# Two rotated key blocks staged over the projection weights, and three reorderings at the end of attention and in the first expert chunk

## The chip, the cores and the metric

The kernel runs on one core of a Trainium2 chip. The metric is device time in microseconds (us) of one execution: median 1260.19 us of 3 runs (1258.43 to 1260.63). The profiled execution took 1260.13 us; its span in the trace is 1258.4 us, so 1.7 us lie around the span.

## The reference

One transformer layer on x of shape (2, 1024, 256): attention, then a mixture of experts, each with a layer norm ahead of it and one behind it.

```python
def attention(x):                       # 32 query heads, 8 key/value groups, 64 per head
    q, k, v = rope(x @ Wq), rope(x @ Wk), x @ Wv
    s = (q @ k.T + alibi) / 8
    s = where(causal, 30 * tanh(s / 30), -inf)
    return softmax(s) @ v @ Wo + bo

def experts(x):                         # 8 experts of 176, top 2, and a shared one of 704
    p = softmax(x @ router.T); keep the 2 best, renormalised
    out = sum_e p_e * (silu(x @ gate_e) * (x @ up_e)) @ down_e
    return out + sigmoid(x @ shared_gate) * shared_mlp(x)

x = x + ln(attention(ln(x)))
x = x + ln(experts(ln(x)))
```

## The kernel before

All of it is float32. A matrix product whose operands are split into a high part (rounded to the type fp32r) and a low part (the rest) takes three matmuls of TensorE: high by high, high by low, low by high (`three`). The code writes out the order of each engine by hand, and semaphores with constant or computed counts tie the engines together.

**Prologue (0 to about 73 us).** x is normalised and transposed (XTh, XTl), and ten projections are made (`PROJECTIONS`): number 0 to 3 and 6 to 9 are key blocks (two halves of the head groups by four blocks of 512 tokens), number 4 and 5 are queries of the first group of heads; the 16 value blocks lie between them. Each projection is rotated (rope): VectorE (DVE) makes the products and sums into EO, ScalarE (ACT) copies the high half to a staging buffer (`rotated`, L829), GpSimd (POOL) subtracts for the low half (`rotated_low`, L1042, which counts up `rope_done`), and the queue of SyncE (SP) stores key blocks to HBM (`store_keys`, L338). The staging buffer of block 6 is KS0 and that of block 7 is KS1, both laid over tiles that come into use later; all others use the halves of ST. ST also holds the rotated queries, which SP copies to QSa and QSb (`move_queries`). So blocks 8 and 9 have to wait until the queries of the first pass have been copied out of ST (`staging_free`, L836, returns `qs_in`), and DVE may write the next queries to ST only after the stores of 8 and 9 have landed (`last_k_stored`).

**Attention (73 to about 920 us).** A pass is one group of heads on one batch: 16 passes (n = 0 to 15), the first two and the last two written out, the others in a hardware loop. A pass has 20 units u (two halves p of 10). For a unit TensorE (PE) makes the scores (L575, L576), ACT the tanh (L889, `capped`) and the exp (L913, `exponential`), POOL masks the diagonal units with AFFINE_SELECT (L1061), POOL and DVE add up the row sums (L1070, L1324 to L1334), and PE multiplies by the values (L597, `context`). PE runs three to four units ahead with the scores. In each pass PE also projects the queries of the next pass in two halves, at units 0 and 4 (`queries`), and each half waits until the staging of the half before it is done (`pe.wait_ge(rope_done, i)`). DVE rotates those queries (`query_products`, `query_parts`).

**Last pass.** `last_pass` (DVE), and the blocks under `if last and b == B - 1` (ACT, POOL), put the norms of the first batch between the units: the new x of batch 0 is normalised by ACT in two calls of four token blocks (`new_x_normalised`, at u = 17 and 19), and POOL clears CT and makes the low halves of the first two tiles of expert weights (`expert_weights_low`, L1036) at `u == PU + 5`.

**First expert chunk (about 927 to 1035 us).** The hidden width of 2112 is cut into 17 tiles j. For each, PE makes gate and up (L460) and spreads the gates over the rows (`gates`, L717), ACT the silu (L974), DVE two products (L1524, L1526), ACT the high part Hh (L983), DVE the low part Hl (`hidden_low`, L1532), and PE the down product two tiles later (L730). From tile 7 on, all gates use one bank, so that `gates` of tile j waits for the products of tile j - 1 (`hid_done`). The norms, transposes and router of batch 1 lie between the tiles on each engine; ACT normalises its x at j = 5 and 6, four blocks each, and its four transposed pairs are read at j = 7 to 10. Three more chunks follow in a loop.

## Time and profile before

| | |
|---|---|
| median of 3 runs | 1260.19 us |
| profiled execution | 1260.13 us, span 1258.4 us |
| PE busy | 1196.9 us (95%) |
| DVE, ACT, POOL busy | 834.5, 768.7, 601.1 us |
| chain that ended last | PE 83%, DVE 5%, ACT 4%, issue 3%, POOL 3% |
| granted TensorE clock, mean | 0.986 |

Busy time is the time in which an engine runs an instruction; the chain follows the work back from the last instruction, at each step to what released it. PE stands nearly always in that chain, so time can be lost or won only where PE waits, or where it runs at the lower of its two clock levels (1.2 instead of 2.4 GHz). The 40 slices of the page show both: PE is below nine tenths in the first slice, in the fourth (94 to 126 us, where the clock is at 8 too), in the three from 881 to 975 us, and in the last.

```profile
PE   5998999999999999999999999999788999999996
PEclk9998999999999999999999999999999999999998
```

### The profile page before, as it was taken

To read this page: it belongs to the slowest core of one execution; us is meant where nothing else is said; L and a number is where in the kernel's file an instruction comes from. 1 tells how busy PE (TensorE), PEld (TensorE's weight loads), DVE (VectorE), ACT (ScalarE), POOL (GpSimd) and SP (SyncE) were. 2 spreads that over 40 slices of the span, in tenths; PEclk is the share of its full clock that TensorE was granted. 3 is DMA by queue.
4 is the path that set the end of the run, shared out by engine and by line. 5 is a ranking of instruction groups with operands and counts; after the bars stand their busy time and mean duration, and the time that the engine had idled before them with its cause. 6 is when DMAs were issued, how large, how long until landed. Compare 5 with 4: busy or idle time off the path is not lost.

```text
span 1258.4 us, 20883 instructions
## 1 busy us (share of the span) xinstructions
PE 1196.9 (95%) x6448; PEld 836.1 (66%) x6448; DVE 834.5 (66%) x1333; ACT 768.7 (61%) x992; POOL 601.1 (48%) x646
## 2 busy tenths in 40 slices
PE   5998999999999999999999999999788999999996
PEld 4764566666666666566665656666367878888885
DVE  7747678577685776857758577586867465454554
ACT  4465676676866767767677676777945534242333
POOL 2455665765756766567575675657613400000000
PEclk9998999999999999999999999999999999999998
DMA  4594332523415234252351423524102200000000
GB/s 163 229 291 114 94 84 60 144 51 93 98 48 138 50 92 110 51 123 50 92 125 46 113 63 80 134 48 122 39 34 75 77 1 18 1 17 0 0 17 17
DMA packets 56519, 100.68 MB, mean 80 GB/s; under 512 B 25449, under 2 KB 31977, under 8 KB 56073
## 3 DMA queue, kind: packets, MB, share of 16 engines
q1 hardware_dynamic: 56475, 100.14, 30.0%
q8 instruction: 23, 0.38, 0.1%
q14 instruction: 21, 0.17, 0.0%
HBM read 34.89 MB, written 14.81 MB: 39 GB/s over the span
## 4 chain that ended last, share of the span: by engine, by line
PE 83%; DVE 5%; ACT 4%; issue 3%; POOL 3%; DMA 1%; SPq 1%; ACTq 0%; POOLq 0%; DVEq 0%
PE PS L460 31%; PE PS L597 18%; PE PS L575 11%; PE PS L576 10%; PE PS L730 7%; PE PS L613 5%; ACT PR L913 1%; POOL sumf L1070 1%; ACT PR L889 1%; PE PS L717 1%; DVE yacc L1524 1%; POOL PR L1061 1%; DMA X<-in_x 1%; SPq L369 1%; DVE yacc L1526 1%
## 5 line engine op out<-in xcount | busy, mean ns | idle before, releaser
L889 ACT ACTIVATE PR<-PS 128x1024 f32<-128x1024 f32 (+1 forms) x320 | 300.0, 938 | 236.5 <-PE PS L576 235.6
L913 ACT ACTIVATE PR<-PR 128x1024 f32<-128x1024 f32 (+1 forms) x320 | 312.5, 977 | 0.0
L597 PE MATMUL PS<-PR,VS 128*64 128x512 f32 (+3 forms) x1536 | 283.3, 495 | 10.9 <-POOL PR L1061 10.7
L575 PE MATMUL PS<-QSa,KKa 128*128 128x512 f32 (+3 forms) x768 | 268.3, 361 | 6.5 <-ACT PR L889 6.5
L576 PE MATMUL PS<-QSb,KKb 68*128 68x512 f32 (+3 forms) x768 | 255.0, 348 | 0.0
L1061 POOL TENSOR_SCALAR_AFFINE_SELECT PR<-PR 128x256 f32<-128x256 f32 x256 | 119.3, 481 | 189.7 <-ACT PR L913 189.7
L597 PEld LDWEIGHTS PS<-PR,VS 128*64 128x64 f32 x1536 | 98.7, 137 | 160.2 <-issue 127.4
L575 PEld LDWEIGHTS PS<-QSa,KKa 128*128 128x128 f32 x768 | 146.5, 191 | 85.6 <-ACT PR L889 46.0
L460 PE MATMUL PS<-XTh,WF 128*128 (+1 forms) x528 | 179.6, 400 | 2.1 <-DVE yacc L1526 1.6
L1070 POOL TENSOR_TENSOR sumf<-sumf,PR 128x512 f32<-128x512 f32 x128 | 160.6, 1285 | 7.7 <-ACT PR L913 7.7
L576 PEld LDWEIGHTS PS<-QSb,KKb 68*128 68x128 f32 x768 | 146.7, 191 | 14.2
L1070 POOL TENSOR_TENSOR sumf<-PR 128x512 f32<-128x512 f32 x64 | 81.6, 1297 | 75.5 <-ACT PR L913 75.5
L460 PEld LDWEIGHTS PS<-XTh,WF 128*128 128x128 f32 x528 | 100.7, 191 | 24.1 <-issue 2.4
L983 ACT CAST Hh<-yacc 128x512 fp32r<-128x512 f32 (+1 forms) x68 | 42.2, 620 | 111.4 <-DVE yacc L1526 111.4
L1524 DVE TENSOR_TENSOR yacc<-PS,yacc 128x512 f32<-128x512 f32 (+1 forms) x68 | 46.9, 690 | 88.7 <-ACT yacc L974 88.6
L730 PE MATMUL PS<-WF,Hh 128*128 128x256 f32 (+1 forms) x544 | 102.0, 285 | 3.4 <-ACT Hh L983 2.6
L460 PE MATMUL PS<-XTl,WF 128*128 (+1 forms) x264 | 105.2, 398 | 0.0
L1345 DVE TENSOR_TENSOR yacc<-PS,yacc 128x1024 f32<-128x1024 f32 x29 | 35.5, 1224 | 98.9 <-PE PS L460 98.9
L730 PEld LDWEIGHTS PS<-WF,Hh 128*128 128x128 f32 (+1 forms) x544 | 89.1, 192 | 10.4 <-DVE CT L1428 3.1
L1282 DVE STREAM_TRANSPOSE EO<-PS 128x512 f32<-128x512 f32 x64 | 45.8, 716 | 61.1 <-PE PS L613 61.1
L974 ACT ACTIVATE yacc<-PS 128x512 f32<-128x512 f32 (+1 forms) x68 | 40.5, 596 | 69.9 <-PE PS L717 45.7
L1070 POOL TENSOR_TENSOR sum<-sum,PR 128x256 f32<-128x256 f32 x64 | 70.8, 1106 | 15.0 <-POOL PR L1061 9.4
(151 smaller groups left out, 2090.9 us busy)
## 6 DMA issues: line engine op xcount, KB each, us to landing
QSa<-ST SPq DMA_DIRECT2D x256, 128.0 KB, 2.4
QSb<-ST SPq DMA_DIRECT2D x128, 128.0 KB, 2.4
KKa<-ks_scratch SPq DMA_DIRECT2D x64, 128.0 KB
WFr<-in_wf SPq DMA_DIRECT2D x17, 384.0 KB, 3.1
ks_scratch<-ST SPq DMA_DIRECT2D x6, 1024.0 KB, 4.0
v_scratch<-V SPq DMA_DIRECT2D x2, 2048.0 KB, 7.3
KKb<-ks_scratch SPq DMA_DIRECT2D x32, 128.0 KB
VS<-v_scratch SPq DMA_DIRECT2D x16, 256.0 KB, 3.0
```

What stands on the lines that cost most here:

```text
L460: mm = pe.matmul(dst, a, b, start=first and i == 0, stop=last and i == len(terms) - 1, **kw)
L575: pe.matmul(dst, KKa[b][:, keys], QSa[:, 2 * p + hh, q], start=True, stop=False)
L576: mm = pe.matmul(dst, KKb[b][0:68, keys], QSb[0:68, 2 * p + hh, q], start=False, stop=True)
L597: mm = pe.matmul(CTX[s0 // CH][DH * hh:DH * (hh + 1), s0 % CH:s0 % CH + w], VS[b][:, t, :], PR[:, u % NP, col:col + w], start=v in CHUNK_S ...
L613: mm = pe.matmul(SUM[c][DH * hh:DH * (hh + 1), :], ones[:], acc[:, hh, :], start=True, stop=True, skip_group_check=True)
L730: mm = pe.matmul(dst, a[units(j), j % NH, tok], w_[units(j), j, w], start=j == 0 and i == 0 and t % 2 == 0, stop=j == NT - 1 and i == 2, s ...
L889: act.activation(PR[:, u % NP, 0:w], SC[:, u % 2, 0:w], ACT.Tanh, scale=1.0 / (CAP * DH ** 0.5)).then_inc(tanh_done, 1)
L913: act.activation(PR[:, u % NP, 0:w], PR[:, u % NP, 0:w], ACT.Exp, scale=CAP).then_inc(exp_done, 1)
L1061: done = pool.affine_select(out=spot, in_=spot, compare_op=ALU.is_ge, fill=0.0, base=0, pattern=[[0, 2], [1, P]], channel_multiplier=-1)
L1070: pool.tensor_tensor(out, a, b, ALU.add).then_inc(pool_summed, 1)
L1282: own.add(dve.transpose(TS, SUM[c]))
L1524: own.add(dve.tensor_tensor(h, up, sg[units(j), j % 2, :], ALU.mult))
```

## The change

1. Two new tiles, KS2 and KS3, are declared where CTh01 and its followers lie, which is where the projection weights Wh and Wl lay; blocks 8 and 9 are staged there, not in ST. ACT copies block 8 ahead of the first tanh and block 9 after the exp of unit 2, and both wait for all projections (`proj_done`) instead of `qs_in`. POOL makes the low half of block 8 ahead of the first mask. DVE no longer waits for `last_k_stored` ahead of its first query staging, but at the start of the second half (p = 1) of the first pass; its wait for `ks1_stored` moves behind the query products.
2. In the last pass POOL's clearing of CT and its two expert weight tiles move from behind unit 15 to behind the mask of unit 19.
3. In the first expert chunk ACT normalises the x of batch 1 in four calls of two blocks (j = 5 to 8). DVE makes `hidden_low` of tile 0 ahead of the statistics of the attention output, and reads the first gates ahead of the last `add_out`.

```diff
@@ -192,6 +192,10 @@
         sum0 = sb(att, "sum0", [P, 2, CH])
         sumf = sb(att, "sumf", [P, 2, CH])
         for p, k in ((1, 0), (0, 1), (1, 1), (0, 2), (1, 2)):
+            if (p, k) == (0, 1):
+                with ExitStack() as early:
+                    KS2 = sb(early, "KS2", [P, 4, CH], F32R)
+                    KS3 = sb(early, "KS3", [P, 4, CH], F32R)
             CTh[p, k] = sb(att, f"CTh{p}{k}", [P, TPC, P], F32R)
             CTl[p, k] = sb(att, f"CTl{p}{k}", [P, TPC, P], F32R)
         att.close()
@@ -298,7 +302,7 @@
         def staging(i):
 
             half = slice(CH * (i % 2), CH * (i % 2 + 1))
-            return KS0[:] if i == 6 else KS1[:] if i == 7 else ST[:, :, half]
+            return {6: KS0, 7: KS1, 8: KS2, 9: KS3}[i][:] if i >= 6 else ST[:, :, half]
 
         QT = 16 * 12
         M = 4 * B * G
@@ -804,10 +808,10 @@
                 act.wait_ge(var_ready, i + 1)
                 act.activation(std[:, t0:t0 + blocks], vareps[:, t0:t0 + blocks], ACT.Sqrt).then_inc(std_ready, 1)
 
-            def normalised(i, t0, src, dst, signal):
+            def normalised(i, t0, src, dst, signal, blocks=TPC):
 
                 act.wait_ge(ln_ready, i + 1)
-                for t in range(TPC):
+                for t in range(blocks):
                     b = t0 + t
                     act.activation(dst(t), src(t), ACT.Identity, bias=nbias[:, b:b + 1], scale=rstd[:, b:b + 1]
                                    ).then_inc(signal, 1)
@@ -839,7 +843,7 @@
                     return []
                 if i < 6:
                     return [(k_stored[i % 2], 16 * (i // 2))]
-                return [(qs_in[p], QT) for p in range(2)]
+                return [(proj_done, NPRE)]
 
             def x_normalised(i):
                 block_of = lambda t: X[:, TPC * i + t, :]
@@ -902,9 +906,9 @@
                     act.wait_ge(ks1_stored, 16)
                 act.copy(CX[:, c % 2, :], CTX[c % 2]).then_inc(ctx_read, 1)
 
-            def new_x_normalised(b, half):
-                t0 = HB * b + TPC * half
-                normalised(NX + 2 * b + 1, t0, lambda t: X2[:, t0 + t, :], lambda t: yacc[:, t0 + t, :], xn_ready)
+            def new_x_normalised(b, block, blocks):
+                t0 = HB * b + block
+                normalised(NX + 2 * b + 1, t0, lambda t: X2[:, t0 + t, :], lambda t: yacc[:, t0 + t, :], xn_ready, blocks)
 
             def exponential(n, u):
 
@@ -923,8 +927,8 @@
                         if u in CONTEXT_COPIED and not (u == 1 and first and b == 0):
                             context_copied(n, CONTEXT_COPIED[u])
                         exponential(n, u)
-                        if first and b == 0 and u in (3, 4):
-                            rotated(5 + u)
+                        if first and b == 0 and u == 2:
+                            rotated(9)
                         if last and b == B - 1:
                             if u == 8:
                                 roots(NX, 0, HB)
@@ -937,13 +941,14 @@
                             if u == 15:
                                 roots(NX + 1, 0, HB)
                             if u == 17:
-                                new_x_normalised(0, 0)
+                                new_x_normalised(0, 0, TPC)
                             if u == 18:
                                 for i in range(2):
                                     transposed(NB // 2 + i, SD[:, i, :])
                             if u == 19:
-                                new_x_normalised(0, 1)
-
+                                new_x_normalised(0, TPC, TPC)
+
+            rotated(8)
             capped(0, 0)
             body(0, first=True)
             with act.Fori(1, G - 1) as g:
@@ -989,8 +994,8 @@
                     hidden(NT * q + j, j, not first)
                     if first:
                         spare = PS[:, 5, :]
-                        if j in (5, 6):
-                            new_x_normalised(1, j - 5)
+                        if 5 <= j < 9:
+                            new_x_normalised(1, 2 * (j - 5), 2)
                         if 7 <= j < 11:
                             transposed(NB // 2 + HB // 2 + j - 7, spare)
                         if j in (11, 12):
@@ -1045,7 +1050,7 @@
                 pool.tensor_tensor(staging(i)[:, 2:4, :], EO[i % 2][:], staging(i)[:, 0:2, :].bitcast(F32), ALU.subtract
                                    ).then_inc(rope_done, 1)
 
-            for i in range(8):
+            for i in range(9):
                 rotated_low(i)
 
             def masked(n, u):
@@ -1111,7 +1116,6 @@
                         if v in (4, 5, 6):
                             full_sums(n, u)
                         if first and b == 0 and u == 2:
-                            rotated_low(8)
                             rotated_low(9)
                         if u == PU + 7 and b == 0:
                             if not isinstance(g, int) or g >= 1:
@@ -1127,7 +1131,7 @@
                                 for i in range(2):
                                     pool.wait_ge(qs_in[i], QT * B * G)
                                 pool.memset(SL[:].bitcast(F32), 0.0).then_inc(sel_zero, 1)
-                            if u == PU + 5:
+                            if u == PU + 9:
                                 pool.wait_ge(sel_ready, 1)
                                 pool.memset(CT[:].bitcast(F32), 0.0).then_inc(ct_zero, 1)
                                 expert_weights_low(0)
@@ -1465,16 +1469,17 @@
                         m = 4 * n + 2 * p
                         i = NPROJ + 2 * n + 2
                         before = not (first and b == 0 and p == 0)
+                        if first and b == 0 and p == 1:
+                            dve.wait_ge(last_k_stored, 16 * 3)
                         if before:
                             inverse_sums(m - 1, 1)
                             normalise(n - (p == 0), 1 - p, b if p == 1 else 1 - b)
-                        else:
-                            dve.wait_ge(rope_done, NPRE)
-                            dve.wait_ge(ks1_stored, 16)
                         if p == 0:
-                            query_products(i, 0, [(rope_done, i)])
-                            query_parts(0, [(qs_in[k], QT * (n + 1)) for k in range(2)]
-                                        + ([(last_k_stored, 16 * 3)] if first and b == 0 else []))
+                            query_products(i, 0, [(rope_done, i if before else NPRE - 1)])
+                            if not before:
+                                dve.wait_ge(rope_done, NPRE)
+                                dve.wait_ge(ks1_stored, 16)
+                            query_parts(0, [(qs_in[k], QT * (n + 1)) for k in range(2)])
                         if p == 1 and not (first and b == 0):
                             add_out(n - 1, 1 - b, 1)
                         inverse_sums(m, 0)
@@ -1510,8 +1515,8 @@
             router_read(0, PS[:, 2, :])
             two_best(0)
             weigh(0)
+            gates_read(0, 0, PS[:, 5, :])
             add_out(B * G - 1, 1, 1)
-            gates_read(0, 0, PS[:, 5, :])
 
             def hidden(n, j, gate_bank, started):
 
@@ -1541,6 +1546,7 @@
                     if j == 1:
                         gates_read(0, 1, SD[:, 1, :])
                     if j == 0:
+                        hidden_low(j, j, False)
                         for half in range(2):
                             attention_blocks(1, half)
                         variances(1)
@@ -1561,7 +1567,8 @@
                         weigh(1)
                     if j in (15, 16):
                         gates_read(1, j - 15, spare)
-                    hidden_low(j, j, False)
+                    if j > 0:
+                        hidden_low(j, j, False)
 
             def chunk(q):
                 for j in range(NT):
```

Where the instructions stand. On ACT, from the last key copy of the prologue to the third and fourth units of attention (KS, ST: staging; PR: probabilities), before:

```order
L827 COPY V<-PS 128x512 [waits v_psum] x2
L889 ACT_TABLE_LOAD [waits v_stored0]
L889 ACTIVATE PR<-PS 128x1024 [waits qk_done]
L889 ACTIVATE PR<-PS 128x1024 [waits v_stored0,qk_done]
L913 ACTIVATE PR<-PR 128x1024 [waits tanh_done]
L889 ACTIVATE PR<-PS 128x512 [waits v_stored0,qk_done]
L913 ACTIVATE PR<-PR 128x1024 [waits tanh_done]
L889 ACTIVATE PR<-PS 128x1024 [waits v_stored0,qk_done]
L913 ACTIVATE PR<-PR 128x512 [waits tanh_done]
L889 ACTIVATE PR<-PS 128x1024 [waits v_stored1,qk_done]
L913 ACTIVATE PR<-PR 128x1024 [waits tanh_done]
L834 CAST ST<-EO 128x2x512 [waits qs_in1,qs_in0,eo_ready]
```

and now:

```order
L831 COPY V<-PS 128x512 [waits v_psum] x2
L838 CAST KS<-EO 128x1024 [waits proj_done,eo_ready]
L893 ACT_TABLE_LOAD [waits v_stored0]
L893 ACTIVATE PR<-PS 128x1024 [waits qk_done]
L893 ACTIVATE PR<-PS 128x1024 [waits v_stored0,qk_done]
L917 ACTIVATE PR<-PR 128x1024 [waits tanh_done]
L893 ACTIVATE PR<-PS 128x512 [waits v_stored0,qk_done]
L917 ACTIVATE PR<-PR 128x1024 [waits tanh_done]
L893 ACTIVATE PR<-PS 128x1024 [waits v_stored0,qk_done]
L917 ACTIVATE PR<-PR 128x512 [waits tanh_done]
L838 CAST KS<-EO 128x1024 [waits proj_done,eo_ready]
```

The copy of block 8 stands ahead of the table load and the first tanh, that of block 9 two units earlier than block 8 stood, and neither waits for `qs_in`. On DVE, at the first staging of queries, before:

```order
L1229 TENSOR_TENSOR EO<-PS,CS 128x1024 [waits proj_done,ks1_stored,rope_done,bo_in]
L1231 TENSOR_TENSOR PS<-PS,CS 128x1024 [waits dve_step]
L1237 TENSOR_TENSOR PS<-EO,PS 128x512 [waits dve_step]
L1238 TENSOR_TENSOR PS<-EO,PS 128x512
L1242 CAST ST<-PS 128x2x512 [waits qs_in1,last_k_stored,qs_in0,dve_step]
L1246 TENSOR_TENSOR ST<-PS,ST 128x2x512 [waits dve_step]
```

and now:

```order
L1233 TENSOR_TENSOR EO<-PS,CS 128x1024 [waits rope_done,proj_done,bo_in]
L1235 TENSOR_TENSOR PS<-PS,CS 128x1024 [waits dve_step]
L1241 TENSOR_TENSOR PS<-EO,PS 128x512 [waits dve_step,ks1_stored,rope_done]
L1242 TENSOR_TENSOR PS<-EO,PS 128x512
L1246 CAST ST<-PS 128x2x512 [waits qs_in1,qs_in0,dve_step]
L1250 TENSOR_TENSOR ST<-PS,ST 128x2x512 [waits dve_step]
```

The wait for `last_k_stored` is gone from the copy to ST, and `ks1_stored` is waited for two instructions later. On POOL, at the end of the last pass (L1061 or L1066: masks; sumf: row sums; WF: expert weights), before:

```order
L1070 TENSOR_TENSOR sumf<-sumf,PR 128x512 [waits pool_summed,exp_done]
L1070 TENSOR_TENSOR sumf<-sumf,PR 128x512 [waits pool_summed]
L1132 MEMSET CT 128x2048 [waits sel_ready]
L1036 TENSOR_TENSOR WF<-WFr,WF 128x768 [waits wfh_ready] x2
L1070 TENSOR_TENSOR sumf<-sumf,PR 128x512 [waits pool_summed,exp_done]
L1070 TENSOR_TENSOR sumf<-sumf,PR 128x512 [waits pool_summed]
L1061 AFFINE_SELECT PR<-PR 128x2x128 [waits exp_done] x2
L1061 AFFINE_SELECT PR<-PR 128x2x128
L1061 AFFINE_SELECT PR<-PR 128x2x128 [waits exp_done]
```

and now:

```order
L1075 TENSOR_TENSOR sumf<-sumf,PR 128x512 [waits pool_summed,exp_done]
L1075 TENSOR_TENSOR sumf<-sumf,PR 128x512 [waits pool_summed]
L1075 TENSOR_TENSOR sumf<-sumf,PR 128x512 [waits pool_summed,exp_done]
L1075 TENSOR_TENSOR sumf<-sumf,PR 128x512 [waits pool_summed]
L1066 AFFINE_SELECT PR<-PR 128x2x128 [waits exp_done] x2
L1066 AFFINE_SELECT PR<-PR 128x2x128
L1066 AFFINE_SELECT PR<-PR 128x2x128 [waits exp_done]
L1136 MEMSET CT 128x2048 [waits sel_ready]
L1041 TENSOR_TENSOR WF<-WFr,WF 128x768 [waits wfh_ready] x2
```

The memset and the weight subtractions stood ahead of the last two row sums and of all the masks of units 17 to 19, and stand behind them now.

## Rows read from the trace of the kernel before

**Rows 1.** waits of PE, whole span: who waited, for what, total us, times, longest

```profile
PE PS L597 <- POOL PR L1061: 10.7, 9, 4.7
...
PE PS L460 <- DVE ST L1246: 5.9, 1, 5.9
...
PE PS L717 <- DVE yacc L1526: 1.8, 1, 1.8
```

**Rows 2.** waits of PE between 136 and 870 us

```profile
PE PS L597 <- POOL PR L1061: 3.5, 6, 0.6
```

**Rows 3.** timeline, PE, 64 to 140 us: start, us, instruction, idle before

```profile
93.26 1.89 PE L597 MATMUL PS<-PR,VS 128*64 128x512 f32 x8
101.08 0.79 PE L460 MATMUL PS<-XTh,WQh 128*128 128x512 f32 x1 [5.94 <-DVE ST L1246]
...
131.34 1.98 PE L597 MATMUL PS<-PR,VS 128*64 128x512 f32 x4 [1.88 <-POOL PR L1061]
```

**Rows 4.** busy time, clock, DMA share and GB/s in four stretches

```profile
84.00:96.00 12.00, 8.92 (x42) 4.59 (x40) 3.29 (x4) 9.06 (x10) 8.98 (x6) 1.00 0.99 362
101.00:108.00 7.00, 6.92 (x20) 5.58 (x20) 6.20 (x10) 0.56 (x2) 0.00 (x0) 0.55 0.50 135
131.00:136.00 5.00, 4.66 (x18) 2.78 (x20) 2.77 (x3) 0.76 (x1) 4.04 (x6) 0.66 0.90 206
973.00:978.00 5.00, 5.00 (x24) 4.46 (x24) 2.05 (x3) 3.58 (x7) 1.83 (x1) 0.66 0.29 79
```

**Rows 5.** timeline, DVE, 64 to 140 us

```profile
92.64 1.23 DVE L1229 TENSOR_TENSOR EO<-PS,CS 128x1024 f32<-128x1024 f32 x1 [15.08 <-POOL ST L1045]
...
98.54 1.22 DVE L1242 CAST ST<-PS 128x1024 fp32r<-128x1024 f32 x1 [2.08 <-DMA ks_scratch<-ST]
99.80 1.22 DVE L1246 TENSOR_TENSOR ST<-PS,ST 128x1024 fp32r<-128x1024 f32 x1
```

**Rows 6.** timeline, ACT, 64 to 140 us

```profile
71.49 1.28 ACT L889 ACT_TABLE_LOAD   x1
74.61 2.13 ACT L889 ACTIVATE PR<-PS 128x1024 f32<-128x1024 f32 x2 [1.83 <-PE PS L576]
...
86.22 1.04 ACT L834 CAST ST<-EO 128x1024 fp32r<-128x1024 f32 x1 [3.81 <-DMA QSb<-ST]
...
91.32 0.59 ACT L903 COPY CX<-PS 128x512 f32<-128x512 f32 x1 [0.33 <-DMA ks_scratch<-KS]
```

**Rows 7.** DMA issues in flight from 84.5 to 91 us, median us to landing

```profile
ks_scratch<-KS SPq DMA_DIRECT2D x1, 1024.0 KB, 7.5
```

**Rows 8.** timeline, SP's queue, 64 to 140 us

```profile
83.12 1.42 SPq L343 DMA_DIRECT2D ks_scratch<-KS  x2
```

**Rows 9.** timeline, POOL, 876 to 1020 us

```profile
904.99 1.80 POOL L1132 MEMSET CT<- 128x2048 f32 x1
906.75 3.59 POOL L1036 TENSOR_TENSOR WF<-WFr,WF 128x768 fp32r<-128x768 f32 x2
910.29 2.50 POOL L1070 TENSOR_TENSOR sumf<-sumf,PR 128x512 f32<-128x512 f32 x2
912.74 0.42 POOL L1061 TENSOR_SCALAR_AFFINE_SELECT PR<-PR 128x256 f32<-128x256 f32 x1
```

**Rows 10.** timeline, ACT, 876 to 1020 us

```profile
906.33 1.05 ACT L913 ACTIVATE PR<-PR 128x1024 f32<-128x1024 f32 x1
...
910.40 2.08 ACT L812 ACTIVATE yacc<-X,nbias,rstd 128x256 f32<-128x256 f32 x4 [1.16 <-DVE nbias L1180]
...
967.99 2.07 ACT L812 ACTIVATE yacc<-X,nbias,rstd 128x256 f32<-128x256 f32 x4
```

**Rows 11.** timeline, DVE, 903 to 975 us

```profile
906.85 1.75 DVE L1178 TENSOR_TENSOR rstd<-rstd,newton 128x8 f32<-128x8 f32 x1
...
944.71 0.68 DVE L1532 TENSOR_TENSOR Hl<-yacc,Hh 128x512 fp32r<-128x512 f32 x1
```

**Rows 12.** timeline, PE, 954 to 990 us

```profile
972.78 0.50 PE L717 MATMUL PS<-CT,SL 128*128 128x512 f32 x1 [1.77 <-DVE yacc L1526]
```

## The prediction

> **What bounds the kernel now.** I read the waits of TensorE (PE) over the whole span first, since PE stands in nearly all of the chain. The reader is to see how short that list is: 10.7 us on masks that POOL makes, 5.9 us in one piece on DVE's low half of the staged queries (L1246), 1.8 us in one piece on DVE's product in the first expert chunk [rows 1]. In the loop of attention, 136 to 870 us, PE waits 3.5 us in all [rows 2]: a lead won ahead of the loop is carried through it, as there is no slack there that could absorb it. What can be won lies at two ends, around 100 us and from 905 to 978 us. Then I read the timelines there, engine by engine, and last the granted clock, because PE runs at the lower level (1.2 GHz) for some us behind its longer waits: 0.55 of full speed over 101 to 108 us, 0.66 over 131 to 136 and over 973 to 978 [rows 4].
>
> Around 100 us the chain runs so. ACT may copy key block 8 to ST only once the queries have left it, at 86.22 [rows 6]. Block 9 follows, POOL makes both low halves, DVE gets free at 92.64 [rows 5]. It rotates its queries, then waits again until the stores of blocks 8 and 9 have landed, at 98.54, copies, and subtracts until 101.0. PE, which had started its last values at 93.26, waits 5.94 us for that and starts the second half of the queries at 101.08 [rows 3], at the low clock.
>
> **The change, part 1: key blocks 8 and 9 in a room of their own.**
> - *ACT's start.* Block 8 is copied ahead of the table load (1.28 us) and the first tanh. Its sums are ready near 73.7, the copy takes about 1.0, so the load ends at 73.7 + 1.0 + 1.3 = 76.0 instead of lying in a gap, and the tanh starts 1.4 us later than at 74.61 [rows 6]. PE stands still for some 2 us near 77 and may fall to the low clock for 3 us. This is covered: ACT waits at 91.32 anyway for the store of block 7 (`ks1_stored`), and until there it has six tanh, four exps and a copy of 1024 columns, some 1.0 us each (2.13 for two [rows 6]), and two operations of half the width: 12 us from 76.0, and up to 1.5 for the scores behind PE's projection, so it is through by about 89.5. PE, with 2 us lost and up to 2 more at the low clock, is by about 91.5. Without that cover it would cost 1.4 us.
> - *DVE.* ACT's copy of block 9 ends near 82.7. The two copies and two subtractions took 92.5 - 86.2 = 6.3 us when both were serial; POOL, which now has only one left behind its first sums, is through at about 88.3. The products of the queries need PE's projection, done near 85.5, and take 2.5 us, so they are over before the next wait, `ks1_stored` at 91.3. From there two sums (1.3), the copy (1.22) and the subtraction (1.22) [rows 5] give 91.35 + 3.75 = 95.1.
> - *PE.* Its values of units 4 and 5 hang on the same `ks1_stored` through ACT's copy of CX at 91.32, and end at about 94.9 as now. The projection starts at 95.2 instead of 101.08: **5.9 us**. The wait of 0.3 us leaves the clock up, which gives back 7.0 x (1 - 0.55) = 3.1 us [rows 4]: **3.1 us**. Together 9.0.
> - *What is late next.* DVE, which idled some 0.6 us for PE here, now comes only 7 to 8 us earlier to the row sums of the first half, so PE may wait 0.7 us there; it then stands 1.1 instead of 1.88 us before the value product at 131.34 [rows 3], since POOL's chain leads up to that and is 9 us earlier as a whole. If so the clock stays up behind it. 5 x (1 - 0.66) = 1.7 us can be had; POOL's masks of units 18 and 19, behind the split of WO, take about half of it back. I take **0.8**, between 0 and 1.7.
> - *SP.* The stores of 8 and 9 are issued earlier but the DMA engines were at 0.99 of their time from 84 to 96 us [rows 4], so `last_k_stored` comes at best 2 us earlier. DVE's new wait for it at the half is then some 3 us in the past, and the keys of batch 1 are loaded some 15 us before PE wants them. Cost 0.
>
> Block 7's store was issued at about 83.8, in the pair at 83.12 [rows 8], and landed 7.5 us later [rows 7], with block 6 ahead of it. At 362 GB/s or more [rows 4] 1 MB takes up to 2.9 us. Block 8 now goes on the queue right behind it. The whole term of 9.0 hangs on block 7 not landing later: if the two share the engines, it lands up to 2.9 us later.
>
> The Trainium skill (DMA: Bandwidth & Descriptors, Queues, rings and completion order) says that each DMA engine takes the descriptors of a ring in order, but that a later one may finish its write ahead of an earlier one, and that completion is not first in, first out for an issuing engine. By the first half of that the term is 9.0, by the second it could shrink by the 2.9.
>
> **Part 2: POOL behind the last mask.** Now POOL runs the memset (1.80) and two subtractions (3.59) from 904.99, then the row sums of unit 16 (2.50 from 910.29), then the mask of unit 17 at 912.74 [rows 9]; PE waits 4.7 us for it, its longest [rows 1]. The exp of unit 16 is ready at 907.4 [rows 10]. So the sums can start there and the mask ends at 907.4 + 2.5 + 0.45 = 910.4 instead of 913.15: 2.8 us earlier. A second gain lies beside it: DVE's small operations of the norm take 1.75 us each where POOL subtracts (906.85) [rows 11] and ACT waits 1.16 us for the result until 910.40 [rows 10]. With POOL idle from 905.05 to 907.4 they should end by 906.7, and ACT would go on right behind its exp, at 909.2. This makes the exps of 18 and 19 some 1.2 and over 2.8 us earlier, so that they do not eat the first gain. What could: the low clock, which now starts at 913 and would still be down, and the moved work, which now lies beside DVE's last row sums. Its own consumers are far: the first expert tile is wanted near 924, and it ends at about 921. I take **2.8 us**, between 1.2 and 3.6. If the moved 5.4 us stretched the DVE work beside it one for one, the term would be -2.6.
>
> **Part 3: first expert chunk.** Four norm blocks stand on the path at 967.99 (2.07 us) ahead of the silu whose product PE waits for at 972.78 [rows 10, 12]. Two go behind: **1.0 us**. The remaining wait of PE, 1.77 - 1.0, leaves the clock up: 5 x (1 - 0.66) = **1.7 us** [rows 4], between 0 and 1.7. In tiles 7 and 8 ACT has 1.0 us more each: **-0.4**, between 0 and -1.0. `hidden_low` of tile 0 (0.68 us at 944.71 [rows 11]) moves ahead of the statistics, where it must wait for ACT's Hh, about 0.7 us: **-0.7**; now it is hidden behind the statistics. The gates read ahead of `add_out` give ACT's first silu 0.3 us, as its table load ends just then: **+0.2**. Sum 1.8.
>
> **Sum.** 9.0 + 0.8 + 2.8 + 1.8 = 14.4 us. Against the profiled execution, 1260.13 (which stands 0.06 below the median), this is 1245.7 us.
>
> **The rivals.**
> - *A: block 7 lands late.* The engines share between blocks 7 and 8. For it: both are ready to go while the engines are full [rows 4]. Against it: 7.5 us for the second of two stores, with 1 MB per 2.5 to 2.9 us, looks like one behind the other. 1245.7 + 2.9 = 1248.6 us.
> - *B: POOL's work only moves its cost.* It falls on DVE's last sums and transposes, and the term of part 2 is 0; the clock in part 3 stays low too. 1245.7 + 2.8 + 1.7 = 1250.2 us.
> - *C: part 1 does not do what it says.* Another wait holds the staging of the first queries until 98 us or later. What speaks for it is that `last_k_stored`, `ks1_stored`, `rope_done` and `qs_in` all end within 15 us there. Parts 2 and 3 alone: 1260.1 - 4.6 = 1255.5 us.
> - *D: slower.* The loop of attention. Entered in another phase, DVE's and POOL's row sums fall on each other more often, POOL's masks come late, and PE waits in each of about 30 half passes. The price of a wait is the mean of those there are, 10.7 / 9 = 1.2 us [rows 1]: 30 x 1.2 = 36 us, less the 3.5 there now [rows 2], gives 1245.7 + 32.5 = 1278 us. It decides from (14.4 + 3.5) / 30 = 0.6 us for a half pass. Six such waits in the loop, 0.6 us each, speak for it; against it, that PE sets the phase in each pass and is never starved long.
>
> **How the numbers follow.** Forecast 0.62, with its own range of 1243 to 1248. A 0.13, B 0.12, C 0.06, D 0.03; 0.04 are left for a loss of several of these together that ends near no change. The range: down to 1242.5 (the upper ends of part 1's clock and part 2, and of ACT's 0.4, 2.1 us together, and some more for DVE), up to 1251.5, past A and B; C, D and the rest are left out. A measurement of this kernel can tell about 0.2%, 2.5 us, from no change. Faster by more than that: the forecast, A, B, C and a part of the rest, 0.94; within it 0.03; slower 0.03.
>
> **What would show it.** Part 1: PE's wait of 5.9 us on L1246 is gone, the query projection starts at 95 to 96 us, and the clock between 95 and 108 us is 1.00; ACT still waits for ks_scratch<-KS near 91. If that wait ends at 93 or later, it is A. Part 2: the wait for POOL ahead of the value product of unit 17 falls from 4.7 to about 2 us, and no operation of the norm chain on DVE takes over 0.3 us. Part 3: the wait ahead of L717 is under 1 us. The loop: PE's waits between the ends stay below 5 us; over 18 us there would be D. A wait of 4 us or more that is new on PE in the first 110 us would make the forecast wrong.

## The result, and the profile after

The changed kernel takes 1246.02 us, the median of 4 runs (1245.20 to 1250.01), against 1260.40 us of before beside it (4 runs): a ratio of 0.991, 95% interval 0.989 to 0.9931. The profiled execution is the slowest of the four, 1250.01 us with a span of 1248.1, so the traces of the two differ by 10.3 us where the medians differ by 14.4. In two later sessions the same kernel had medians of 1249.24 and 1248.33 us. Over all 13 runs the median is 1248.33, against 1258.8 over the 36 runs of before that were timed beside the kernels of this document: 10.5 us less, 0.8%, and this is the better figure. The one trace of before (1260.13 us) is 1.3 us longer than that median, so the leads over it that follow come out some 1.3 us above what the medians say.

I read the waits of PE first, as before. Columns: who waited, for what, us in total, times, longest.

```profile
PE PS L601 <- POOL PR L1066: 7.2, 8, 1.9
...
PE PS L579 <- ACT PR L893: 5.5, 4, 1.8
PE PS L734 <- DVE CT L1432: 3.4, 1, 3.4
...
PE PS L464 <- POOL WF L1041: 1.4, 1, 1.4
...
PE PS L721 <- DVE yacc L1531: 0.6, 1, 0.6
```

The wait of 5.9 us on the low half of the staged queries [rows 1] is gone, and so is the one of 4.7 us on a mask. POOL's masks fell from 10.7 to 7.2 us, the wait in the expert chunk from 1.8 to 0.6. New is a wait of 1.8 us on the tanh near 77 us. In the first expert chunk 1.4 us on a low half of expert weights stand where 1.6 us on a DVE product stood, and 3.4 us on CT where 2.6 us on Hh stood. Between 136 and 870 us the list is word for word that of [rows 2], with new line numbers:

```profile
PE PS L601 <- POOL PR L1066: 3.5, 6, 0.6
```

The timeline of PE at the front of attention:

```profile
77.49 0.39 PE L579 MATMUL PS<-QSa,KKa 128*128 128x256 f32 x1 [1.81 <-ACT PR L893]
...
96.54 0.50 PE L464 MATMUL PS<-XTh,WQh 128*128 128x512 f32 x1
...
124.02 1.08 PE L601 MATMUL PS<-PR,VS 128*64 128x512 f32 x4 [1.89 <-POOL PR L1066]
```

The projection starts at 96.54 instead of 101.08 [rows 3]. The value product behind the WO split still waits 1.89 us. The stretches around these rows (us; busy time of PE, PEld, DVE, ACT, POOL; clock; DMA share; GB/s):

```profile
76.00:86.00 10.00, 8.46 (x27) 4.89 (x28) 2.65 (x3) 8.96 (x11) 6.92 (x9) 0.66 0.93 242
...
101.00:108.00 7.00, 7.00 (x41) 4.26 (x40) 6.90 (x9) 5.86 (x9) 2.04 (x4) 1.00 0.28 77
120.00:133.00 13.00, 11.12 (x50) 7.17 (x50) 5.57 (x7) 7.61 (x10) 8.82 (x12) 0.74 0.77 186
973.00:978.00 5.00, 5.00 (x32) 4.37 (x31) 2.81 (x5) 3.32 (x6) 2.42 (x2) 1.00 0.24 82
```

The low clock has left the stretches of [rows 4] at 101 and 973 us, as forecast (the second not for the reason forecast, as will be seen). It has come up at 76 to 86 us, where before it was not, and in this execution it is still there behind the wait at 124 us.

The page shows both in its 40 slices of 31 us: PE's fourth slice is now full, and the clock row has its 8 no longer in the fourth slice but in the third (the fall near 80 us) and the fifth (the one behind 124 us).

```profile
PE   5999999999999999999999999999788999999996
...
PEclk9989899999999999999999999999999999999998
```

**Where the time came from.** The same instruction was found in both traces at six places, and its start compared: the lead over before, in us. 602 is a transpose in the loop; 919, PE's first router matmul; 939 and 949, the silu of tiles 0 and 2; 990, that of tile 10; 1254, the start of the last addition. The last two columns are the whole span and what the clock cost, by 10 us stretches: each stretch times one less its clock, in us of full speed. The fall in the last 6 to 9 us of the span, which all of them have, is left out.

| kernel | 602 | 919 | 939 | 949 | 990 | 1254 | span | low clock, us lost near |
|---|---|---|---|---|---|---|---|---|
| before | 0 | 0 | 0 | 0 | 0 | 0 | 0 | 101: 3.4, 131: 1.7, 911: 3.4, 947: 1.7, 974: 1.7, 1018: 1.7 |
| changed | 5.6 | 7.9 | 8.1 | 7.4 | 9.3 | 9.3 | 10.3 | 80: 3.4, 127: 3.4, 905: 3.4, 943: 1.7, 1012: 1.7 |
| after_again | 7.2 | 9.4 | 9.6 | 8.8 | 10.7 | 10.7 | 11.7 | 80: 3.4, 905: 3.4, 1010: 1.7 |
| after_b | 7.4 | 9.6 | 9.8 | 9.0 | 11.0 | 10.9 | 11.9 | 80: 3.4, 905: 3.4, 943: 1.7, 1010: 1.7 |
| p1_only | 7.4 | 7.3 | 7.3 | 7.3 | 8.2 | 8.2 | 9.2 | 80: 3.4, 905: 3.4, 935: 3.4, 1013: 1.7 |
| p2_only | 1.2 | 3.4 | 3.4 | 3.4 | 3.4 | 4.4 | 4.4 | 101: 5.1, 911: 3.4, 974: 1.7 |
| no_norm | 7.4 | 9.7 | 10.0 | 9.2 | 10.1 | 11.1 | 12.1 | 80: 3.4, 905: 3.4, 943: 1.7 |
| no_hl | 7.6 | 10.0 | 10.2 | 10.2 | 12.1 | 12.1 | 13.1 | 80: 3.4, 905: 3.4, 1010: 1.7 |
| no_gr | 7.7 | 10.1 | 10.1 | 9.4 | 11.3 | 11.3 | 12.2 | 80: 3.4, 905: 3.4, 939: 1.7, 1010: 1.7 |
| p13 | 10.5 | 7.8 | 8.0 | 7.3 | 9.2 | 10.2 | 11.2 | 79: 3.4, 880: 5.1, 905: 3.4, 935: 3.4 |
| later8 | 9.3 | 9.8 | 10.0 | 9.2 | 11.1 | 12.2 | 13.1 | 882: 5.1, 905: 1.7, 935: 3.4 |
| tanh_first | 9.1 | 9.6 | 9.9 | 9.1 | 11.0 | 12.0 | 13.0 | 882: 5.1, 905: 1.7, 935: 3.4 |
| later8_no_hl | 8.3 | 8.8 | 9.1 | 9.1 | 10.9 | 12.0 | 12.9 | 883: 5.1, 905: 1.7, 935: 3.4 |
| later8_no_hl_b | 8.2 | 11.0 | 11.3 | 11.3 | 13.2 | 14.2 | 15.1 | 92: 1.7, 905: 1.7, 935: 3.4 |

In the changed kernel (row after_b, whose time, 1248.33 us, is its median): part 1 gives 7.4, part 2 2.2, part 3 1.4, and 1.0 us more lies behind the last addition. Together 11.9 (the terms are rounded). Two of these have to be read with care:

- p1_only, which has nothing of part 3, gains 0.9 between 949 and 990 us too, where the clock did not fall near 974. So of the 1.4 some 0.9 comes with part 1, and part 3 itself is worth some 0.4.
- p2_only runs the code of before up to 602 us and is yet 1.2 ahead of it there. Before has a fall of the clock near 131 us that p2_only has not, and the lead grows from 0.4 to 1.2 across it. Against p2_only, part 1 gives 6.2 instead of 7.4.

### The profile page after: what moved, and what is told of

It is laid out like the page before. It is cut to its first block, busy times and chain, and to the rows that moved or that the text cites. A ratio compares the mean times of both kernels' runs of the same rounds, so it can differ in the third digit from the quotient of the medians.

```text
span 1248.1 us, 20882 instructions
## 1 busy us (share of the span) xinstructions
PE 1199.0 (96%) x6448; PEld 836.6 (67%) x6448; DVE 832.5 (67%) x1333; ACT 768.9 (62%) x992; POOL 602.8 (48%) x646
## 4 chain that ended last, share of the span: by engine, by line
PE 84%; DVE 7%; ACT 4%; issue 3%; POOL 2%; DMA 1%; SPq 0%; ACTq 0%; POOLq 0%; DVEq 0%
PE PS L464 31%; PE PS L601 19%; PE PS L579 11%; PE PS L580 10%; PE PS L734 6%; PE PS L617 5%; ACT PR L917 1%; ACT PR L893 1%; PE PS L721 1%; DVE yacc L1529 1%; DVE X L1374 1%; POOL sumf L1075 1%; DVE yacc L1531 1%; POOL PR L1066 1%; DMA X<-in_x 1%
## 5 line engine op out<-in xcount | busy, mean ns | idle before, releaser
L1066 POOL TENSOR_SCALAR_AFFINE_SELECT PR<-PR 128x256 f32<-128x256 f32 x256 | 120.2, 484 | 181.2 <-ACT PR L917 181.2
L580 PEld LDWEIGHTS PS<-QSb,KKb 68*128 68x128 f32 x768 | 147.4, 192 | 14.4
L734 PEld LDWEIGHTS PS<-WF,Hh 128*128 128x128 f32 (+1 forms) x544 | 88.3, 190 | 11.2 <-DVE CT L1432 3.9
```

The lines of the kernel that those rows point to most:

```text
L580: mm = pe.matmul(dst, KKb[b][0:68, keys], QSb[0:68, 2 * p + hh, q], start=False, stop=True)
L734: mm = pe.matmul(dst, a[units(j), j % NH, tok], w_[units(j), j, w], start=j == 0 and i == 0 and t % 2 == 0, stop=j == NT - 1 and i == 2, s ...
L1066: done = pool.affine_select(out=spot, in_=spot, compare_op=ALU.is_ge, fill=0.0, base=0, pattern=[[0, 2], [1, P]], channel_multiplier=-1)
```

## The experiments

The theory after the first comparison: parts 1 to 3 are additive and work as forecast, and what part 1 lacks is lost at its start, where block 8's copy makes PE wait and the clock fall. The rival: the loss lies in the room or the stores themselves, or in the whole profile of one execution. The second theory is that falls of the clock do not sit in fixed places, so that single times tell less than the marks above.

**The changed kernel again (after_again).** No edit.

> The changed kernel once more, unaltered, for a second profile. In its first profile (1250.0 us, while its three other runs took 1245.2 to 1246.6) TensorE ran at 0.61 of full speed over 76 to 84 us and at 0.74 over 120 to 133 us. Theory (low clock): the stretches at 1.2 GHz behind the two waits of 1.8 us at 76 and at 122 us differ in length from run to run and cost the 4 us; this profile, if it takes 1245 to 1247, shows a shorter one at one of the two places, and the unit that was 5.6 us ahead of the kernel before is 8 to 10 ahead. Rival (fixed cost): both stretches are as long as before and the time lies elsewhere, in the loop or at the output.

1249.24 us (1247.97 to 1250.09), ratio 0.9921, interval 0.9905 to 0.9938: the 1245 to 1247 us of the theory missed, and so did its lead of 8 to 10. Its trace is that of the changed kernel except for the clock: no fall behind the wait at 124 us, and the loop is reached 7.2 us ahead instead of 5.6. So 1.6 us of the first profiled execution was that fall.

**Part 1 alone (p1_only), part 2 alone (p2_only).** The hunks of the other parts taken back; two of those for p1_only (those of `add_out` and `hidden_low` are undone as well):

```diff
-                            if u == PU + 9:
+                            if u == PU + 5:
                                 pool.wait_ge(sel_ready, 1)
-                        if 5 <= j < 9:
-                            new_x_normalised(1, 2 * (j - 5), 2)
+                        if j in (5, 6):
+                            new_x_normalised(1, TPC * (j - 5), TPC)
```

> Part 1 of the change alone: key blocks 8 and 9 in KS2 and KS3, all else as before. Forecast of record: 9.8 us less than before, 1250.4 us. From the first profile of the changed kernel, where this part was worth only 5.6 us at its place: 1254.6 us. Theory (low clock, varying): between the two, 1250 to 1252 in most runs, and the last pass and the first expert chunk exactly as before, 4.7 us wait of TensorE on POOL's mask included.

> Part 2 alone: POOL's clearing of CT and its two expert weight tiles behind the mask of unit 19, all else as before. Forecast of record 2.8 us, from the profile of the changed kernel 2.3 us: 1257.5 to 1258.1 us. Rival (POOL's work only moves its cost): 1260.4, no change.

p1_only: 1250.65 us (1248.80 to 1253.45), ratio 0.9933 (0.9911 to 0.9955). p2_only: 1255.82 us (1252.02 to 1257.03), ratio 0.997 (0.9955 to 0.9985). In the table p1_only stays at 7.3 to 7.4 from 602 to 949 us, and p2_only gains 2.2 between 602 and 919. What the changed kernel gains between those marks (2.2 to 2.5 in after_b, no_hl, no_gr, no_norm) is what part 2 gives alone. The parts are additive: p1_only 9.2, part 2 some 2.2 and part 3 some 0.4 make 11.8 of the 11.9 of after_b. Both expectations missed in a detail: the first expert chunk of p1_only was not as before (its clock), and p2_only came 1.7 us under the range expected of it (in its trace 1.2 of the lead arise before 602 us, and 1.0 behind 990, where the clock did not fall near 1018; neither comes from the change).

**Block 8 later (later8) and only its copy later (tanh_first).** Both keep the room of block 8; only its place in the order moves.

```diff
                         exponential(n, u)
+                        if first and b == 0 and u == 1:      # tanh_first: u == 0
+                            rotated(8)
...
-            rotated(8)
             capped(0, 0)
...
-            for i in range(9):                               # later8 alone
+            for i in range(8):
                 rotated_low(i)
...
                             masked(n, u)
+                        if first and b == 0 and u == 1:      # later8 alone
+                            rotated_low(8)
```

> The changed kernel, with ACT's copy of key block 8 behind the exp of unit 1 instead of ahead of the first tanh, and POOL's low half of it behind the mask of unit 1. So the first tanh starts at 74.6 again and TensorE does not stand near 77 us. Theory (low clock): no low clock between 76 and 86 us, ACT is again held by the store of block 7 at 91.3, the second query projection starts at 95.2 instead of 96.6, and the kernel takes 1243.5 to 1245.5 us, 1 to 2 less than the changed one. Rival (the store sets the pace in any case): the projection starts at 96.6 as before and the time is that of the changed kernel, 1246.

> The changed kernel with ACT's copy of key block 8 behind the first tanh and exp instead of ahead of them; GpSimd's order as in the changed kernel. Theory (what is missing of part 1 is PE's new wait of 1.4 to 1.8 us near 77 us, for the late first exps, and the low clock that has followed it in all seven runs with the block ahead): the wait near 77 us is under 0.5 us, the clock from 76 to 88 us is 1.00, and the loop is reached 9 to 9.8 us ahead of before instead of 7.2 to 7.7. Rival (the missing part is the room or the stores themselves): the loop is still reached 7.2 to 7.7 us ahead.

later8: 1247.79 us (1247.11 to 1248.76), ratio 0.9912 (0.9895 to 0.9928). tanh_first: 1247.64 us (1247.24 to 1247.97), ratio 0.9908 (0.9893 to 0.9923). Both reach the loop 9.1 to 9.3 us ahead, where every kernel with block 8 in front reached it 5.6 to 7.7 ahead (one that had started 2.8 us early left out). The two runs further down that also have block 8 later reached it 8.3 and 8.2 ahead: in one the first tanh came 0.9 us later than in later8, in the other the clock fell near 92 us. The timeline of PE in tanh_first, and the stretch around it:

```profile
79.59 0.50 PE L579 MATMUL PS<-QSa,KKa 128*128 128x512 f32 x1 [1.12 <-ACT PR L893]
81.99 1.40 PE L601 MATMUL PS<-PR,VS 128*64 128x512 f32 x6 [1.20 <-POOL PR L1067]
```

```profile
76.00:86.00 10.00, 7.22 (x34) 4.57 (x34) 1.70 (x3) 8.65 (x11) 6.73 (x8) 1.00 0.98 248
```

and its timeline of ACT:

```profile
91.71 0.59 ACT L907 COPY CX<-PS 128x512 f32<-128x512 f32 x1 [0.95 <-DMA ks_scratch<-KS]
```

PE waits 2.3 us in these two, more than in the changed kernel, so the expected "under 0.5 us" missed. But the clock stays at 1.00, and that alone moves the front: ACT now comes early enough to wait 0.95 us for the store of block 7, which is the cover that the prediction had counted on. The rival that the room or the stores hold part 1 back is out. Neither kernel is much faster as a whole: in both profiled executions the clock fell at 880 us instead, which took 1.7 us or more back between 602 and 919 us; the 1243.5 to 1245.5 us expected of later8 were missed.

**Part 2 undone in the changed kernel (p13).**

```diff
-                            if u == PU + 9:
+                            if u == PU + 5:
```

> The changed kernel with part 2 undone: GpSimd's memset and two low weight tiles again between the exps of units 15 and 17, ahead of the last masks. Theory (part 2 is additive, 2.3 us by the trace of the changed kernel): the stage from the last loop pass to PE's router projection is 2.0 to 2.8 us longer than in the changed kernel, DVE's small operations of the norm take 1.7 us again, and the whole is 2 to 3 us slower. Rival (its cost is only moved): less than 1 us.

1249.02 us (1248.15 to 1251.88), ratio 0.9919 (0.9898 to 0.9941): some 0.7 us over after_b, less than expected, but from another session and within what the clock moves. Its profiled execution began 2.8 us earlier (ACT took the second root of the first norm at 11.0 instead of 13.15 us) and between 602 and 919 its lead shrank by 2.7 where that of the changed kernel grew by 2.2: 4.9 us apart. p1_only, whose code between these marks is the same and whose clock did not fall at 880 us, lost 0.1 there. So 2.6 of the 4.9 belong to that fall, and 2.3 to part 2, as p1_only and p2_only say too; the whole time alone is inconclusive. It does show the mechanism, in the timelines of DVE and of POOL:

```profile
897.89 0.90 DVE L1180 TENSOR_SCALAR newton<-newton 128x8 f32<-128x8 f32 x1
898.82 1.73 DVE L1182 TENSOR_TENSOR rstd<-rstd,newton 128x8 f32<-128x8 f32 x1
900.59 1.72 DVE L1184 SCALAR_TENSOR_TENSOR nbias<-mv,rstd 128x8 f32<-128x8 f32 x1
```

```profile
896.96 1.80 POOL L1136 MEMSET CT<- 128x2048 f32 x1
898.72 3.57 POOL L1041 TENSOR_TENSOR WF<-WFr,WF 128x768 fp32r<-128x768 f32 x2
```

Two DVE operations of 8 columns each last as long as one of POOL's two subtractions, and the one before them ends with the memset. In the changed kernel the same line takes

```profile
900.70 0.17 DVE L1182 TENSOR_TENSOR rstd<-rstd,newton 128x8 f32<-128x8 f32 x1
```

The Trainium skill (SBUF — State Buffer, Summary: rules for kernel authors) says that where a DVE operation has two inputs in SBUF and a GpSimd operation reads SBUF, the second to issue is blocked until the first has finished. The durations of the last two DVE operations agree: 1.73 and 1.72 us against 3.57 / 2.

**Three pieces of part 3.** The norm in two calls of four (no_norm), `hidden_low` of tile 0 behind the statistics (no_hl), `add_out` ahead of the gates (no_gr).

```diff
-                        if 5 <= j < 9:                       # no_norm
-                            new_x_normalised(1, 2 * (j - 5), 2)
+                        if j in (5, 6):
+                            new_x_normalised(1, TPC * (j - 5), TPC)
...
-                        hidden_low(j, j, False)              # no_hl, at j == 0
...
-                    if j > 0:
-                        hidden_low(j, j, False)
+                    hidden_low(j, j, False)
...
-            gates_read(0, 0, PS[:, 5, :])                    # no_gr
             add_out(B * G - 1, 1, 1)
+            gates_read(0, 0, PS[:, 5, :])
```

> The changed kernel with the second norm's last eight blocks in two calls of four (at the second tiles 5 and 6 of the first expert chunk) instead of four calls of two. Theory (the prediction's term of 1.0 us plus a chance of low clock): four blocks on ACT stand again ahead of the silu whose product PE waits for, so PE waits 1.5 to 1.8 us for L721 instead of 0.6, and the stage from the first product of tile 0 to tile 9 is 0.6 to 1.0 us longer by the trace; with a fall of the clock behind that wait 1.7 us more. Whole: 0.6 to 2.7 us over the changed kernel. Rival (ACT in tiles 7 and 8 pays as much as is won): L479's wait of 0.4 us near 971 goes too, and the stage is within 0.2 us.

> The changed kernel with the low half of the first tile's hidden values back behind the statistics on DVE. Theory (the prediction's term of -0.7 us): moved ahead, it makes DVE wait 0.7 us for ACT's Hh and delays what follows on DVE, the sums of the norm among it; put back, the mark hidden(1) on ACT comes 0.6 to 0.8 us earlier against gates(0) (7.36 us behind it in before, 7.74 in after), and the whole is 0.5 to 0.8 us faster than the changed kernel. Rival: PE then waits for Hl of tile 0 instead (0.7 us on L734), nothing is gained or up to 0.7 is lost.

> The changed kernel with the order of before at the start of the experts: add_out of the last attention half ahead of the reading of the gates. Theory (that the swap costs what was not foreseen): POOL's third low weight tile waits for add_out, so with add_out first it starts about 1 us earlier and PE's new wait of 1.36 us on L464 for POOL's weights goes; the gates come 0.7 us later and with them the first silu. Net: 0 to 0.7 us faster than the changed kernel. Rival (the prediction's +0.2): the silu stands on the path and the kernel is 0.2 to 0.7 us slower.

Whole times: 1248.12 (1247.91 to 1249.23), 1248.53 (1247.15 to 1248.77) and 1246.83 us (1244.70 to 1249.30), ratios 0.991, 0.9911 and 0.9895 (0.9871 to 0.9918). They overlap, so the marks decide.

*no_norm* gains 0.9 between 949 and 990 us, where the changed kernel gains 1.9: the blocks are worth 1.0. The other 0.9 is the clock, which fell near 974 in before and in p2_only and in no kernel with part 1. That it stayed up has nothing to do with a shorter wait, since the wait is back, nor with part 3 at all, since it stayed up in p1_only too:

```profile
963.63 0.50 PE L721 MATMUL PS<-CT,SL 128*128 128x512 f32 x1 [1.59 <-DVE yacc L1531]
```

In the changed kernel the same row has 0.60, and the blocks that moved into tiles 7 and 8 show as a new wait of 0.43 us:

```profile
964.44 0.50 PE L721 MATMUL PS<-CT,SL 128*128 128x512 f32 x1 [0.60 <-DVE yacc L1531]
971.69 0.63 PE L479 MATMUL PS<-idn,yacc 128*128 128x128 f32 x4 [0.43 <-DVE XTl L1196]
```

*no_hl* has 10.2 at 939 and at 949 us. Every kernel with `hidden_low` ahead of the statistics falls by 0.8 there; those with it behind (before, p1_only, p2_only, and the two below) do not. This part of the change loses 0.8 us:

```profile
933.84 0.69 DVE L1537 TENSOR_TENSOR Hl<-yacc,Hh 128x512 fp32r<-128x512 f32 x1 [0.68 <-ACT Hh L988]
```

DVE waits 0.68 us and then runs 0.69 before the eight statistics. PE's wait for the first down product shows the price: in the changed kernel it is 3.4 us, for CT, which DVE makes behind the statistics; in no_hl it is 2.7 us, put down to Hh, much as in before (2.6). The whole time does not show it (1248.53 us, against 1248.33 of after_b in another session), though 0.5 to 0.8 us less were expected.

*no_gr* has no gain between 919 and 939 us, the changed kernel 0.25. The new wait of 1.36 us on POOL's weights, which I had taken for an unforeseen loss, costs nothing: without it PE waits 1.56 us at the same matmul for DVE, and the stretch from 939 to 949 us costs 0.8 with either. My theory fell, the prediction's +0.2 holds. PE in no_gr:

```profile
928.58 0.73 PE L721 MATMUL PS<-CT,SL 128*128 128x512 f32 x2 [1.47 <-DVE CT L1432]
931.30 0.48 PE L464 MATMUL PS<-XTh,WF 128*128 128x512 f32 x1 [1.56 <-DVE yacc L1531]
```

**The two orders together (later8_no_hl, and again as later8_no_hl_b), beside the changed kernel (after_b).** The edits of later8 and no_hl.

> The changed kernel with two orders changed: block 8 copied and its low half made behind the exp and mask of unit 1, and the low half of the first tile's hidden values back behind the statistics. Theory: the two are additive, the loop 1.9 us earlier and the first expert chunk 0.8 us shorter, so 2.7 us under the changed kernel in the same session where the clock falls at the same places behind them, near 0.989 of before. Rival: the falls of the clock near 880 and 930 us, which the run with block 8 later showed, take 1.8 us or more back each time, and it is within 1 us of the changed kernel.

> The changed kernel unaltered once more, beside the version with two orders changed, on one chip in one session. Both theories: 1246 to 1250 us, 0.991 to 0.992 of before; the clock falls near 80 and 900 us in its profiled run.

> The version with two orders changed, unaltered once more. Whether the falls of the clock near 880 and 930 us, which all three versions with block 8 later showed in their profiled run, belong to these versions: if they do, they are there again and the time is again 1245 to 1247.5 us. If where the clock falls is drawn anew in each run, one of them may be missing, and the span is then some 2 us shorter for the fall near 880 and some 1 us for that near 930.

after_b: 1248.33 us (1248.21 to 1249.63), ratio 0.9915 (0.9901 to 0.9929). later8_no_hl in the same session: 1246.25 us (1245.23 to 1247.32), ratio 0.9893 (0.9878 to 0.9909); none of its runs is as long as the shortest of after_b. Again in another session: 1246.26 us (1245.14 to 1246.78), ratio 0.9903. So this version is 2.1 us under the changed kernel, of 2.7 expected, and has the lowest median and ratio of the versions (no_gr's 0.9895 is not told apart from it). Its two profiled executions are the cleanest look at the clock. PE's timeline and two stretches of the first:

```profile
878.69 0.39 PE L579 MATMUL PS<-QSa,KKa 128*128 128x256 f32 x1 [1.37 <-ACT PR L893]
```

```profile
880.00:885.00 5.00, 4.23 (x16) 1.66 (x13) 2.26 (x9) 4.92 (x6) 2.24 (x5) 0.52 0.00 0
885.00:890.00 5.00, 5.00 (x13) 2.48 (x14) 4.86 (x8) 3.76 (x5) 3.10 (x4) 0.50 0.00 0
```

The same two views of the second:

```profile
878.72 0.39 PE L579 MATMUL PS<-QSa,KKa 128*128 128x256 f32 x1 [1.37 <-ACT PR L893]
```

```profile
880.00:885.00 5.00, 3.77 (x22) 2.03 (x18) 3.23 (x10) 5.00 (x7) 2.31 (x5) 1.00 0.00 0
885.00:890.00 5.00, 5.00 (x28) 2.70 (x28) 4.90 (x8) 5.00 (x7) 3.87 (x4) 1.00 0.01 3
```

One program, the same wait at the same time to 0.03 us: once the clock fell, once not, and the stretch from 602 to 919 us took 2.3 us more with the fall. The fall near 880 does not belong to the version. That near 935 came both times and cost nothing: no_hl, with no fall between 910 and 1000 us at all, has the same steps from 919 to 949 to 0.2 us, as PE waits much there. I had expected 1 us.

## Why the prediction was right or wrong

The forecast of 1245.7 us lies 0.3 from the first median, and its own range of 1243 to 1248 holds it. That is in part luck: the median of all 13 runs, 1248.33, lies 2.6 us above the forecast and 0.3 outside that range, and the gain over all runs is 10.5 us where 14.4 were forecast. The terms show why.

- **Part 1, "This is covered" (forecast 9.8, measured 7.4; 5.6 in the profiled execution): the step that failed.** The wait of PE near 77 us came as worked out (1.8 us for "some 2"), and the low clock behind it too. Wrong was that PE could take this up ("PE, with 2 us lost and up to 2 more at the low clock, is by about 91.5"). The low clock cost 3.4 us, not up to 2 (table, near 80). When PE begins the first half of the queries it is 4.0 us late (85.27 instead of 81.24), and from there to the values before shows two waits, 2.2 us, that could make this up:

```profile
88.24 0.50 PE L575 MATMUL PS<-QSa,KKa 128*128 128x512 f32 x1 [0.64 <-ACT PR L889]
...
91.04 0.44 PE L575 MATMUL PS<-QSa,KKa 128*128 128x384 f32 x1 [1.58 <-ACT PR L889]
```

  In the changed kernel PE waits for nothing from 77.49 us until it starts the projection at 96.54: its own backlog sets that start, and neither DVE's staging, done at 95.4, nor block 7's store does. The values ahead of it started at 94.72 instead of 93.26 (in before a wait of 5.9 us followed them). ACT, which I had let run on from the tanh and be through by 89.5, is behind PE too: it stood 4.3 us for scores that PE made only after its half speed from 78 to 85 us and the first half of the queries behind it (timeline of ACT, changed kernel):

```profile
74.05 1.06 ACT L838 CAST KS<-EO 128x1024 fp32r<-128x1024 f32 x1 [2.59 <-DVE EO L1222]
...
89.29 1.03 ACT L893 ACTIVATE PR<-PS 128x1024 f32<-128x1024 f32 x1 [4.32 <-PE PS L580]
```

  The copy of CX came at 92.06 and no longer waited for the store. The projection started at 96.54, not 95.2. Against after_b, tanh_first and later8 put the price at 1.7 to 1.9 us (0.8 and 0.9 by the two runs with block 8 later that had a late start or a fall near 92 us).
- **DVE and POOL in part 1: right to 0.3 us.** The subtraction of the queries ended at 95.4 (forecast 95.1), by the timeline of DVE:

```profile
91.62 0.69 DVE L1241 TENSOR_TENSOR PS<-EO,PS 128x512 f32<-128x512 f32 x1 [0.72 <-DMA ks_scratch<-KS]
...
94.21 1.23 DVE L1250 TENSOR_TENSOR ST<-PS,ST 128x1024 fp32r<-128x1024 f32 x1
```

- **The clock at 101 to 108 us (3.1): right.** 1.00 instead of 0.55.
- **What is late next (0.8): the size is right, but it is not part 1's.** The wait did not shrink (1.89 us, forecast 1.1), so the reason given was wrong: the mask is no more ahead of PE than it was. Yet the clock fell behind it only in the first profiled execution, and in none of the twelve that followed. Between the tanh that before starts at 129 us and the one at 339 us after_b's lead grows from 6.6 to 7.4, and that of p2_only, whose code there is that of before, from 0.4 to 1.2: the same 0.8 without part 1. So of the 9.0 that part 1 was to give ahead of this, 6.6 came.
- **Rival A: out.** The store of block 7 had landed at 91.6 with block 8's behind it in the queue, 0.3 us later than before, not 2.9. By that the trace agrees with the first half of the rule that the prediction had taken from the Trainium skill (DMA: Bandwidth & Descriptors, Queues, rings and completion order), and shows nothing of the second.
- **Rival C: out**, by the projection at 96.54. **Rival D: out**, by the 3.5 us in six waits, unchanged.
- **Part 2 (forecast 2.8, measured 2.2 to 2.5): mechanism right, size off by 0.5.** The DVE stretch is gone, and POOL's mask came as forecast: 912.74 - 904.38 = 8.4, less the 5.6 of lead, is 2.8. Half a microsecond goes behind it. The fall of the clock that follows the wait lay on idle time in before and lies on work now. The stretch in before:

```profile
910.00:915.00 5.00, 1.79 (x4) 0.29 (x4) 3.57 (x5) 3.50 (x6) 4.19 (x6) 0.50 0.79 298
```

  and in the changed kernel the mask on POOL, and the stretch behind it:

```profile
904.38 0.40 POOL L1066 TENSOR_SCALAR_AFFINE_SELECT PR<-PR 128x256 f32<-128x256 f32 x1
```

```profile
905.00:910.00 5.00, 5.00 (x18) 2.26 (x20) 2.37 (x4) 3.92 (x8) 0.83 (x3) 0.50 0.27 96
```

  In later8_no_hl_b, where that fall cost 1.7 instead of 3.4 us, part 2 gives exactly 2.8. That the fall is the cause is worked out from these, not tried by itself. Rival B (the term is 0) is out.
- **Part 3 (forecast 1.8, measured 1.4, of which 0.4 to 0.5 its own).** By its terms: gates first +0.25 (forecast 0.2), `hidden_low` -0.8 (-0.7), the blocks with what ACT pays in tiles 7 and 8 together 1.0 (0.6), the clock 0.95 (1.7). The clock term was over-sized, and its reason, the shorter wait, was wrong, as no_norm shows; p1_only has the same 0.9, so no piece of part 3 brings it. Why the clock stays up near 974 in every execution with part 1 is open.
- **Not foreseen: 1.0 us behind the last addition**, in every kernel with part 1. The last stores land sooner; first the changed kernel, then before:

```profile
out<-yacc SPq DMA_DIRECT2D x2, 256.0 KB, 2.2
```

```profile
out<-yacc SPq DMA_DIRECT2D x2, 256.0 KB, 2.7
```

  The traces show one thing that goes with it. In before and p2_only one 8 KB packet of the DMA queue that the profile calls instruction starts 2.4 and 2.5 us ahead of the end, while these stores are under way, and takes 0.6 and 0.7 us; in all twelve executions with part 1 the same packet starts 1.1 to 1.4 us after the end. That it delays the stores, and that the changed code moved it, fits but was not tried.

So 14.4 becomes -2.4 (part 1), -0.6, -0.4 and +1.0: 12.0. What brings the first median to 14.4 is not in a trace, as those three runs have none. It is not the clock alone: their mean clock is 0.989, the same as in the profiled run of after_b, which took 1248.33 us. p13's start shows one thing that can: an execution may be 2.8 us ahead by the end of the projections. That this was so there is argued, not shown.

## What to carry to other kernels

A cover ("that engine waits here anyway") has to be followed through every engine that feeds the covered one, at the clock that they will have: here ACT had time to spare, but PE, which makes its input and carries the chain, did not. Put early work behind the first instruction that the busiest engine waits for, not ahead of it: here two traces reached the loop 1.7 to 1.9 us sooner for it, two others, with a late start or another fall of the clock, 0.8 to 0.9. Before a gain in clock is credited to a change, look at a run without that change: 0.8 and 0.9 us of the terms here came without the part that they were booked to. Where the clock makes single runs differ by 2 us, align the traces at a few marks and compare the leads, since the marks told steps of 0.25 us apart where the medians could not part 1 us.

## What the runs showed of the hardware that I had not expected

- The fall of the clock is not fixed by the kernel: behind one and the same wait of 1.37 us it came in four of the twelve executions with part 1 and stayed away in the others, at a price of 1.7 to 2.6 us. Before and p2_only, one code up to 602 us, fell near 100 and 131 us in the one trace and near 93 and 100 us in the other. Behind the wait of 1.4 to 1.8 us near 77 us it came in all eight, behind 1.12 and 1.20 us close together (tanh_first) not at all. The Trainium skill (TensorE: Matmul & The Clock Gate, Part 1) calls the number of slow matmuls at the start of one kernel run-variable. What varied in these traces is not that start but whether the clock fell at all in the middle.
- A fall over idle time is all but free: with that near 935 us PE was busy 5.8 us of 6.8, without it (no_hl) 3.3 us of 7.0, at the same leads. So a wait that is shortened can turn the fall behind it into a cost (by the working above, 0.5 us at 905 us).
- An execution of unchanged work can come 2.8 us sooner through its first 60 us than the others (p13, where the first norm's second root came 2.1 us earlier, one of 14 traces); this alone is 0.2% of the kernel.
